# One transformer block with relative-position attention: every score matmul in a 64x32 tile, the value block moved between the two halves of a pair of steps

**Profile.** How to read it: one execution, slowest core, us unless ns; L and a number is a source line. 1 busy time by engine, 2 the same in 40 slices (tenths; PEclk the granted TensorE clock), 3 DMA queues, 4 the chain that set the end, 5 groups by cost and what they waited for, 6 DMA issues and landing times. The chain is left out here.

```text
span 2222.9 us, 95810 instructions
## 1 busy us (share of the span) xinstructions
PE 2107.9 (95%) x41840; PEld 986.1 (44%) x41840; DVE 1762.7 (79%) x2212; ACT 1108.4 (50%) x2095; POOL 1152.4 (52%) x1371
## 2 busy tenths in 40 slices
PE   6995999999999999999999999999994699999998
PEld 4563333334343333333333333333332455666665
DVE  5674888888888888888888888888882788888885
ACT  3563555555555555555555555555551344444444
POOL 2233666666666666666666666666660333222231
PEclk9997999999999999999999999999997799999999
DMA  5678221232212412124122231232004133333331
GB/s 157 218 230 184 25 50 23 47 60 31 47 23 47 65 26 47 23 49 65 23 47 37 45 55 23 47 48 41 5 14 106 56 96 94 94 90 79 79 83 34
DMA packets 313002, 145.46 MB, mean 65 GB/s; under 512 B 213764, under 2 KB 294052, under 8 KB 312532
## 3 DMA queue, kind: packets, MB, share of 16 engines
q1 hardware_dynamic: 294740, 122.73, 26.9%
q10 hardware_dynamic: 17920, 17.42, 2.6%
HBM read 95.41 MB, written 44.70 MB: 63 GB/s over the span
## 5 line engine op out<-in xcount | busy, mean ns | idle before, releaser
L786 PE MATMUL s_ps<-e_shift,stat_e 128*32 128x512 f16 x12288 | 849.1, 382 | 3.1 <-POOL stat_e L690 3.1
L752 DVE TENSOR_REDUCE neg_max<-s_ps 128x2 f32<-128x1024 f32 x512 | 627.1, 1225 | 243.8 <-PE s_ps L802 243.2
L686 POOL TENSOR_TENSOR stat_k<-q_rep,mask_b 128x128 f16<-128x128 f16 x1024 | 478.8, 499 | 509.6 <-PE s_ps L802 503.7
L718 ACT ACTIVATE probs<-s_ps,shift 128x512 f32<-128x512 f32 x1024 | 648.4, 684 | 48.6 <-ACT shift L714 1.5
L758 DVE STREAM_TRANSPOSE pt<-probs 128x1024 f32<-128x1024 f32 x513 | 633.3, 1235 | 0.0
L690 POOL TENSOR_TENSOR stat_e<-q_shift,mask_r 128x1024 f16<-128x1024 f16 x256 | 484.9, 1894 | 0.0
L786 PEld LDWEIGHTS s_ps<-e_shift,stat_e 128*32 128x32 f16 x12288 | 282.8, 96 | 437.7 <-issue 200.8
L818 PE MATMUL o_ps<-pt,vq 32*32 32x256 f32 x16992 | 390.8, 386 | 26.7 <-DMA k_rep<-qk_scratch 21.4
L714 ACT ACTIVATE shift<-neg_max 128x2 f32<-128x2 f32 x512 | 104.2, 204 | 613.2 <-DVE neg_max L752 613.2
L786 PE MATMUL s_ps<-k_rep,stat_k 128*32 128x512 f16 x4096 | 398.8, 379 | 0.0
L802 PE MATMUL s_ps<-k_rep,stat_k 64*32 64x512 f16 x4096 | 209.9, 387 | 0.0
(11 more groups left out here) (150 smaller groups left out, 1947.0 us busy)
## 6 DMA issues: line engine op xcount, KB each, us to landing
k_rep<-qk_scratch SPq DMA_DIRECT2D x62, 256.0 KB
qk_scratch<-qk SPq DMA_DIRECT2D x96, 128.0 KB
x_in<-in_x SPq DMA_DIRECT2D x19, 512.0 KB, 6.0
o_scratch<-o_acc SPq DMA_DIRECT2D x68, 128.0 KB, 3.7
v_scratch<-v_sb SPq DMA_DIRECT2D x16, 512.0 KB
vq<-v_scratch SPq DMA_DIRECT2D x64, 128.0 KB, 4.5
inv<-inv_scratch SPq DMA_DIRECT2D x32, 256.0 KB
pv<-o_scratch SPq DMA_DIRECT2D x32, 256.0 KB
```

The lines of the kernel that those rows point to most:

```text
L686: last_ = nc.gpsimd.tensor_tensor(stat_k[:, slot, u], q, m, ALU.mult)
L718: nc.scalar.activation(probs[:, pp, u * T:(u + 1) * T], s_ps[:, pp, u], ACT.Exp, bias=shift[:, pp, u:u + 1], scale=SOFT).then_inc(exp_done, 1)
L752: nc.vector.tensor_reduce(neg_max[:, pp], s_ps[:, pp], AX.X, ALU.max, negate=True)\
L786: last_ = nc.tensor.matmul(s_ps[32 * g:32 * g + 32, half, u], stat(g), moving(g), start=start, stop=stop, skip_group_check=True)
```

**Starting point.**

| what | before |
|---|---|
| median of 3 runs | 2224.05 us (2223.72 to 2225.56) |
| profiled execution, its time | 2224.71 us |
| profiled execution, span of the trace | 2222.9 us |
| PE busy | 2107.9 us (95%) |
| DVE busy | 1762.7 us (79%) |
| ACT busy | 1108.4 us (50%) |
| POOL busy | 1152.4 us (52%) |
| granted PE clock, 400 to 1600 us | 1.00 |

**Computes.**

```python
scores_K = jnp.einsum('bhqd,bhkd->bhqk', Q, K)
scores_E = rel_to_abs(jnp.einsum('bhqd,rhd->bhqr', Q, E))
att = jax.nn.softmax((scores_K + scores_E) / np.sqrt(dh), axis=-1)
O = jnp.einsum('bhqk,bhkd->bhqd', att, V)
```

**Modification.** The three position terms and the high key term of a step were 128x32 tiles (all 128 rows), and only the low key term was in 64x32 tiles. Now every term is a 64x32 tile. A round has 8 matmuls: for each of four column groups the upper 64 rows work on one step and the lower 64 rows on the other. In the first half of a pair (5 rounds) the upper rows have step 0 and the lower rows step 1; in the second half (4 rounds) they are crossed. The value block now stands between the two halves. The wait for the exponentials is now one, for both steps, ahead of the first round, and the crossed half waits for the last matmul of the first.

```diff
--- before.py
+++ after.py
@@ -585,6 +585,7 @@
     v_in = [sem("v_in0"), sem("v_in1")]
     stat_ready = sem("stat_ready")
     s_ready = sem("s_ready")
+    crossed = sem("crossed")
     neg_ready = sem("neg_ready")
     shift_ready = sem("shift_ready")
     exp_done = sem("exp_done")
@@ -779,30 +780,38 @@
 
         @block.tensor
         def _(pe):
-            def scores(hp, step, n, slot, half, sets):
-
-                def strips(u, stat, moving, start, stop):
+            def scores(hp, step, n, slot, half, sets, between):
+                top_low = (slice(0, BG * DH), slice(BG * DH, 2 * BG * DH))
+
+                def round_of(first, stat, moving, start, stop):
                     for g in range(G):
-                        last_ = nc.tensor.matmul(s_ps[32 * g:32 * g + 32, half, u], stat(g), moving(g),
-                                                 start=start, stop=stop, skip_group_check=True)
+                        for part, rows in enumerate(top_low):
+                            u = part if first else 1 - part
+                            last_ = nc.tensor.matmul(s_ps[32 * g:32 * g + 32, half, u], stat(rows, u, g),
+                                                     moving(rows, u, g), start=start, stop=stop, skip_group_check=True)
                     return last_
 
-                for u in (0, 1):
-                    pe.wait_ge(exp_done, n + u + 1)
-                    if half == 0 and u == 0:
-                        pe.wait_ge(stat_ready, sets)
-                    at = S - 1 - step - u
-                    for i, (ql, el) in enumerate(((u, 0), (1 - u, 0), (u, 1))):
-                        strips(u, lambda g: stat_e[:, slot, 2 * half + u, ql, BG * g:BG * g + BG],
-                               lambda g: e_shift[hp][:, el, at:at + T], i == 0, False)
-                    strips(u, lambda g: stat_k[:, slot, 2 * half + u, g], lambda g: k_rep[hp][:, 0, g], False, False)
-                for g in range(G):
-                    for u in (0, 1):
-                        high = slice(u * BG * DH, (u + 1) * BG * DH)
-                        last_ = nc.tensor.matmul(s_ps[32 * g:32 * g + 32, half, u],
-                                                 stat_k[high, slot, 2 * half + u, g], k_rep[hp][high, 1, g],
-                                                 start=False, stop=True, skip_group_check=True)
-                last_.then_inc(s_ready, 1)
+                def position_rounds(first):
+                    for i, (other, el) in enumerate(((0, 0), (1, 0), (0, 1))):
+                        round_of(first,
+                                 lambda rows, u, g: stat_e[rows, slot, 2 * half + u, u ^ other, BG * g:BG * g + BG],
+                                 lambda rows, u, g: e_shift[hp][rows, el, S - 1 - step - u:S - 1 - step - u + T],
+                                 first and i == 0, False)
+
+                def key_round(first, kl, stop):
+                    return round_of(first, lambda rows, u, g: stat_k[rows, slot, 2 * half + u, g],
+                                    lambda rows, u, g: k_rep[hp][rows, kl, g], False, stop)
+
+                pe.wait_ge(exp_done, n + 2)
+                if half == 0:
+                    pe.wait_ge(stat_ready, sets)
+                position_rounds(True)
+                key_round(True, 0, False)
+                key_round(True, 1, False).then_inc(crossed, 1)
+                between()
+                pe.wait_ge(crossed, n // 2 + 1)
+                position_rounds(False)
+                key_round(False, 0, True).then_inc(s_ready, 1)
 
             def values_begin(n):
 
@@ -829,17 +838,20 @@
                     alone(pe, passage_pe)
                     for cp in range(NCH):
                         for i in range(PAIRS):
-                            if i < LAG:
-                                values(1 - hp, cp, NC - LAG + i)
-                            else:
+                            def block():
+                                if i < LAG:
+                                    values(1 - hp, cp, NC - LAG + i)
+                                    return
                                 if i == LAG:
                                     if cp:
                                         pe.wait_ge(v_in[hp], 16 * G * (hh + 1))
                                         alone(pe, passage_pe)
                                     values_begin(hh * (2 * NCH) + (hp * NCH + cp))
                                 values(hp if cp else 1 - hp, 1 - cp, i - LAG)
+
                             sets = hh * (4 * NCH * SETS) + (hp * NCH * SETS + cp * SETS + i // 2 + 1) * 2
-                            scores(hp, cp * CH + 2 * i, hh * (2 * S) + (hp * S + cp * CH + 2 * i), i // 2 % 2, i % 2, sets)
+                            scores(hp, cp * CH + 2 * i, hh * (2 * S) + (hp * S + cp * CH + 2 * i), i // 2 % 2, i % 2,
+                                   sets, block)
             for c in range(NC - LAG, NC):
                 values(1, 0, c)
             values_begin(LAST)
```

**Estimate beforehand.** The prediction took TensorE to bound attention before, and a two-pair loop with the other engines' chain after. It summed 2224 us before + 24 us loop + 42 us copy stalls = 2290 us, range 2245 to 2330.

**After the run.** New time over old: 1.0768, so slower.

| what | before | after |
|---|---|---|
| median | 2223.89 us (2222.77 to 2225.56) | 2394.11 us (2391.65 to 2399.19) |
| ratio to before, 95% interval | | 1.0768 (1.0749 to 1.0787) |
| profiled execution, span of the trace | 2222.9 us | 2393.0 us |
| attention: first to last row maximum (DVE) | 1456.1 us | 1626.5 us |
| PE instructions (loads and matmuls) a pair | 144 | 208 |

A forecast was written before the change was run, and what follows sets the result against it.

The forecast's parts named there:

- nine rounds a pair: TensorE's score rounds in attention: number stays nine; at 0.23 us each plus 0.67 us value block, 2.74 us a pair.
- two terms for the order: In attention, 24 us for the loop over two pairs and 42 us for the later copy out of o_ps.
- TensorE's own time a pair: In attention, TensorE would need 2.74 us a pair, 0.11 us less than the 2.85 us before.
- The loop over two pairs: In attention, (3.1 + 2.74) / 2 = 2.92 us a pair, or 2.87; 10 to 36 us more over 512 pairs.
- the chain of row maxima and exponentials: Other engines' work from a pair's scores to its exponentials, about 3.1 us with its release, no longer behind a value block.
- hoped-for shorter release: End of the chain in attention: a short release, with rounds nearer 0.22 us, would give 2.87 us a pair, not 2.92.
- The stall at the copy: Every 16 pairs, the copy out of o_ps starts 1.1 us later, delaying pair 3; about 1.3 us x 32 = 42 us.
- The slack: At the copy out of o_ps, the loop's own slack would absorb some of 1.8 us, leaving about 1.3 us.

**Why the prediction failed in size.**

**The outcome.** The change made the kernel 170 us slower (2223.89 to 2394.11 us), outside the predicted range of 2245 to 2330 us though on the predicted side. It has two causes, and each of them alone costs most of that. One is the new order: moving the value block to the middle of the pair, with the tiles and the 144 PE instructions (weight loads and matmuls) a pair of before, took 2347.4 us, 123 us over the 2224.7 us of the kernel before beside it. The other is the number of PE instructions, 208 a pair: with the order and tiles of before, and each 512-column round of 128x32 tiles cut into two of 256 columns to reach that number, the kernel took 2376.5 us, 151 us over the 2225.1 us beside it. In the changed kernel the 170 us divide into about 45 us of the slower regular rhythm and some 50 to 57 us at the 32 copies out of o_ps, both from the order, and about 70 us of irregular pauses (by difference), from the instructions. So by this division the order has the larger part; but with the order of before put back the changed kernel lost only 15 us (2379.1 us), with the tiles of before put back 47 us (2347.4 us). The 15 us are no clean price of the order, since the old order lays bare another wait, of 0.3 us a pair. Which cause is the larger depends on which is taken out first.

**The step that failed.** The prediction counted nine rounds a pair before and after and priced them alike; it had no term for the number of instructions. With its two terms for the order at the size that they had in the changed kernel (45 and 52 us instead of 24 and 42), its sum is 2224 + 45 + 52 = 2321 us, inside its range. The missing 70 us of pauses put the time outside.

**TensorE's own time a pair: 2.74 us predicted.** Right. In undisturbed stretches the short distance between row maxima is 2.74 us, against 2.85 us before. The number of rounds stayed nine and one change of tile shape went. The Trainium skill, "TensorEngine Tiling (Array Packing)", section "Tiling Modes", says that changing the tiling mode drains TensorE. The trace of before agrees: weight loads stood idle for 0.42 us ahead of its single 64x32 round, and that round took 0.34 us where the others took 0.23.

**The loop over two pairs: 10 to 36 us predicted, 24 in the sum.** Right in mechanism, too small. The prediction said that the scores of a pair would start right behind those of the pair before, so that the chain of row maxima and exponentials (3.1 us) and TensorE's 2.74 us would form a loop. The trace shows its two terms alternating in the distances between row maxima: 3.13 and 2.74 us, together 5.87 us for two pairs instead of 5.70. That is 0.17 x 256 = 45 us. The chain was taken rightly as 3.1 us at first; what missed was to temper the average of 2.92 us towards 2.87 us on a hoped-for shorter release; 2.94 us came. With the order alone and 2.85 us of own time, 5.96 us came out, as the same sum gives.

**The stall at the copy: 42 us predicted.** Close. The prediction said that the last value block of 16 pairs, now behind five rounds, would delay the copy out of o_ps by 1.1 us, and that pair 3, whose scores wait for the exponentials behind that copy, would start 1.8 us past its turn, less 0.5 us of slack. An undisturbed group of 16 pairs takes 48.6 us where 8 x 5.87 = 47.0 us is the rhythm, so 1.6 us x 32 = 52 us; with the order alone TensorE waited 55.2 us in 32 waits. The slack absorbed some 0.2 us of the 1.8, not 0.5.

**What had no term at all: the instruction stream, about 70 us.** The prediction counted rounds and found them the same, but not instructions: 40 score matmuls with their loads became 72, and with the value block 144 PE instructions a pair became 208. The instruction queue moved 7.13 MB instead of 5.03, which is 64 bytes for each of the 32768 added. TensorE then stops in mid-stream, up to 2.9 us ahead of a weight load, with no semaphore behind it. (After a few of these pauses and of the stalls at the copies its granted clock also fell, to 0.83 over 10 us in four places; an estimate from the rows is some 7 us of the 70.) That it is the number, not the shape or the order, is shown by the kernel before with its own order and 128x32 tiles, whose rounds were cut into halves of 256 columns: the same 208 instructions made it 2376.5 us, 151 us slower, of which 18 us are the slower regular rhythm (5.76 instead of 5.69 us for two pairs). With half of the rounds cut, 176 instructions, it was 2250.4 us. With the tiles of the change but the order of before it took 2379.1 us, and 74 us beyond the regular rhythm remained there; with the order of the change and 144 instructions only 59 us did, 55 us of them waits at the copies.

**The parts do not simply add.** With the last value block of a group moved ahead of its pair, the stall at the copy shrank, but only 21 of some 50 us came back (2373.2 us); waits of matmuls on "issue", for which the profile shows no cause, grew from 35.2 to 45.6 us. All five kernels with 208 instructions, whatever their order and tiles, came to 65.5 to 66.9 PE instructions a microsecond over attention (106496 by 1626.5 to 1590.8 us), while the one with 176 ran at 60.8 and before at 50.6. That suggests a limit of some 66 a microsecond over long stretches, with faster stretches between pauses (208 in 2.74 us are 76), but it is not shown: the regular rhythms of the five lie close together too, at 69 to 72 a microsecond, and single groups of 16 pairs ran at up to 70 (3328 instructions in 47.4 us, with the last value block moved ahead).

**What stays open.** That the pauses are instruction fetch is inferred from their number, their size and the queue's bytes; no row shows a fetch ending a pause. Without the loads of the next head's data (so on stale data) the changed kernel took 2364.3 us, 30 us less, and waits on "issue" fell from 35.2 to 11.2 us, so other transfers make them worse, which a fixed rate of TensorE's sequencer alone would not explain. Nine of the 13 longest waits left began within 3.5 us of the end of the one burst of stores that each head still made, four stood 20 us or more from any; whether a kernel without any other transfer would pause was not run. The Trainium skill, "Runtime: NRT & Kernel Launch", section "Instruction fetch mechanics", says that the program is streamed in blocks of 16 KiB by a DMA queue, and that fetch is hidden behind the rate of issue. The blocks agree (2.10 MB more in 128 more packets of queue 8, 16 KiB each). If the pauses are fetch, the hiding does not hold here.

**What to carry to other kernels.**

Count the instructions of an engine a microsecond as well as its columns: an unrolled TensorE program that is quiet at 51 a microsecond lost 151 us, most of it to pauses, when the same columns were cut so that its regular rhythm asked for 72 a microsecond. And before moving work that fills the time in which another engine prepares the next operand, write down the loop that it closes: (chain + own time) / 2 where the buffer is double, and see which copies wait behind the moved work. A stall that is removed may give back less than its time: here 21 of some 50 us, while other waits grew.

**What the runs showed of the hardware.**

- A 64x32 tile round of eight matmuls with 512 columns streams as fast as a 128x32 round of four, once the shape stays: four of them took 0.87 us in the changed kernel (1196.32 to 1197.19 us), four of the others 0.88 us before. 128x32 rounds cut to 256 columns, also eight matmuls a round, took 0.90 us for four.
- Over attention 208 PE instructions a pair ran at 65.5 to 66.9 a microsecond in five different kernels. In the order and tiles of before, 144 and 176 a pair left 2 and 22 us beyond the regular rhythm, 208 left 138 us.
- Leaving out the loads of the next head's data took 30 us from the changed kernel without touching any matmul.
- The granted clock of TensorE fell to 0.50 for some 3 us in four places of the changed kernel's attention, each time after its matmuls had stopped for 2.6 to 3.5 us in one or two pieces; after most of the 32 stalls at the copies it did not fall.
- The wait of a matmul for the last matmul of the other row half, with nothing between, cost about 0.3 us a pair: with the tiles of the change and the value block ahead of the pair, pairs are 3.02 us apart where 2.74 us is the engine's own time with the wait covered.
